# Vision tower with routed experts: first group's split one round later, second expert weights in four transfers, shift products spread over the last group, routing product one slot later

## The chip, the cores and the metric

One core of a Trainium2 chip runs the whole program. The metric is the device time of one execution in microseconds. Five engines take part: TensorE (PE), VectorE (DVE), ScalarE (ACT), GpSimd (POOL) and SyncE (SP), which issues most transfers.

## What is computed

```
h = patches(x) @ W.T + b                 # 64 images, 196 tokens, 768 -> 192
h = h + attention(layernorm(h))          # 12 heads of 16, partial rotary positions
z = layernorm(h); e = argmax(z @ Wg + bg)
h = h + gelu(z @ W1[e] + b1[e]) @ W2[e] + b2[e]   # 4 experts, one per token
```

All of it is float32; scores are made from queries and keys split into three bfloat16 parts each.

## The kernel before

**Two phases.** Phase 1 handles the 64 images in 16 groups (`NG`) of four (`GI`): patch product, layer norm, queries and keys, attention, output product, and the choice of expert. It writes rows and lists of tokens to DRAM. Phase 2 walks 101 tiles of 128 tokens by these lists and runs the chosen expert. The change touches phase 1 alone.

**Tiles, slots, banks.** A group has 784 tokens, held as `NT` = 7 tiles of 112. Attention of one image is a *step* of 12 *slots*, one per head. In a slot PE makes a head's scores for an image ahead (line 691, `s_bank`), which DVE reduces to maxima (line 1043), and the transposed scores of its own image (line 709, `st_bank`), which ACT exponentiates (line 899). `scores(H)` waits for the maximum of head H - 2, because there are two `s_bank`s. Between these, each slot runs *jobs* for the next group (patches 581 and 587, `trH` 602, `qk` 612, `trQ` 623, `V` 633) and for finished images (`trO`, `trN`, `wo`). Tables at the top of the file give the slot of each job, and every engine walks the same list in the same order. Job products go in turn through three PSUM banks, `work`; the turn is counted out ahead by `work_table`, and a product waits until the bank's former content is read.

**Kinds of body.** The program is a prologue, a first body, 14 bodies in a loop, a last body (group 15, which prepares no further group) and a tail. The prologue prepares group 0 in rounds: in round n it makes patch tile n, norms tile n - 1, makes `qk` of tile n - 2 and `trQ` of tile n - 3. ACT copies `trQ` to `qkT` and rounds it to the first part; DVE subtracts (1059), ACT rounds the rest ("mid"), DVE subtracts again (1065, "low"). After "low" the tile is split, and `split_made` counts it. ACT may copy `qk` of tile t only when tile t - 2 is split.

**SP's queue.** For each image, `stack` waits for its last split tile, writes six transfers of parts to DRAM, waits for them, and issues 12 transfers that bring them back as `qst` and `kst`. SP does this in one fixed order with the loads of x (`load_next`), the first expert weights (`prepare_phase2`, first body) and the rows. PE waits for `stacked` at slot 7, where an image's first score is made one step ahead. Two small transfers on ACT's queue (`nT`, line 861, slot 9) carry the maxima into `qst`; PE waits for them (`shifted`) at slot 0 of the next step.

**The last group.** SP loads `w2` (2304 KB) into the memory of x before the last body, ahead of `stack` of the last image. In the last step PE makes eight products "shift" (line 797, 128 by 384) into the two `s_bank`s, one in each of the slots 0 to 7, and DVE adds each to `w1a_sb` and `w1b_sb` (1178, 1179).

**Routing.** For a finished group DVE makes `hot` and `seen` in slots 10 and 11 of step 1; PE multiplies `seen` by two matrices at step 2, slot 0 (lines 677, 678, job "route"), and DVE makes the places at step 2, slot 1 (lines 1024 to 1034, seven dependent operations).

## Time and profile before

| what | value |
|---|---|
| median of three runs | 1822.97 us (1819.29 to 1828.12) |
| the profiled execution, its own time | 1826.15 us |
| its span in the trace | 1824.3 us |
| granted TensorE clock, mean | 0.964 of 2.4 GHz |
| PE busy | 92% of the span |

The profiled execution is 3.2 us above the median of the runs, and 1.85 us of its time lie outside the span. Phase 1 ends near 1337 us in the trace; the tail and phase 2 follow.

### The profile page before, as it was taken

To read this page: it belongs to the slowest core of one execution; us is meant where nothing else is said; L and a number is where in the kernel's file an instruction comes from. 1 tells how busy PE (TensorE), PEld (TensorE's weight loads), DVE (VectorE), ACT (ScalarE), POOL (GpSimd) and SP (SyncE) were. 2 spreads that over 40 slices of the span, in tenths; PEclk is the share of its full clock that TensorE was granted. 3 is DMA by queue.
4 is the path that set the end of the run, shared out by engine and by line. 5 is a ranking of instruction groups with operands and counts; after the bars stand their busy time and mean duration, and the time that the engine had idled before them with its cause. 6 is when DMAs were issued, how large, how long until landed. Compare 5 with 4: busy or idle time off the path is not lost. (4 is left out here: it accounts for less than half of the span.)

```text
span 1824.3 us, 50690 instructions
## 1 busy us (share of the span) xinstructions
PE 1676.2 (92%) x14254; PEld 1389.1 (76%) x14255; DVE 1166.8 (64%) x3765; ACT 826.1 (45%) x1916; POOL 978.1 (54%) x1537
## 2 busy tenths in 40 slices
PE   5699998999999999999999989998939999999999
PEld 4577777777777777778777777776529999999998
DVE  3466876878677677867868767776544444444443
ACT  1365655555455555555556555554312222222222
POOL 4254656556464555646556565562235555555554
PEclk9899999999999999999999999998659999999999
DMA  4454534435344444444434444434011111111111
GB/s 132 107 144 105 142 103 114 124 91 136 94 106 110 102 129 102 125 101 113 127 92 128 102 114 115 94 85 128 1 34 40 44 46 41 43 40 45 42 43 39
DMA packets 170136, 165.23 MB, mean 91 GB/s; under 512 B 122230, under 2 KB 139090, under 8 KB 169802
## 3 DMA queue, kind: packets, MB, share of 16 engines
q1 hardware_dynamic: 153514, 142.33, 31.0%
q0 software_dynamic: 13344, 19.74, 3.8%
q8 instruction: 105, 1.72, 0.4%
q10 hardware_dynamic: 3072, 0.61, 0.2%
q14 instruction: 101, 0.83, 0.2%
HBM read 113.43 MB, written 48.82 MB: 89 GB/s over the span
## 5 line engine op out<-in xcount | busy, mean ns | idle before, releaser
L1043 DVE TENSOR_REDUCE nmax<-s_bank 98x2 f32<-98x392 f32 x768 | 425.5, 562 | 233.6 <-PE s_bank L691 218.2
L899 ACT ACTIVATE prob<-st_bank 98x392 f32<-98x392 f32 x768 | 380.7, 496 | 412.9 <-PE st_bank L709 378.4
L691 PE MATMUL s_bank<-kst,qst 96*98 96x196 bf16 x1536 | 270.0, 259 | 44.1 <-DVE nmax L1043 24.6
L691 PEld LDWEIGHTS s_bank<-kst,qst 96*98 96x98 bf16 x1536 | 164.1, 126 | 144.7 <-DVE nmax L1043 73.1
L709 PE MATMUL st_bank<-qst,kst 98*98 98x196 bf16 x1536 | 257.6, 255 | 7.4 <-DMA qst<-nT 5.7
L1534 ACT ACTIVATE hT<-h_bank 128x768 f32<-128x768 f32 x101 | 81.8, 810 | 338.7 <-PE h_bank L1492 335.5
L1500 PE MATMUL y_bank<-x_sb,hT 128*128 x1212 | 214.1, 327 | 0.9 <-DVE y L1573 0.9
L1262 POOL TENSOR_TENSOR qkT<-qkT,part 96x448 f32<-96x448 f32 x105 | 108.3, 1032 | 194.3 <-ACT part L807 194.3
L1551 DVE TENSOR_SCALAR xn<-got 128x192 f32<-128x192 f32 x202 | 73.2, 403 | 192.8 <-DMA got<-token_rows,row_idx 192.6
L1500 PEld LDWEIGHTS y_bank<-x_sb,hT 128*128 128x128 f32 x1212 | 194.6, 191 | 1.6 <-issue 1.5
L709 PEld LDWEIGHTS st_bank<-qst,kst 98*98 98x98 bf16 x1536 | 157.7, 127 | 37.8 <-issue 24.1
L977 DVE CUSTOM_DVE_ANT_0 junk<-h,wg_sb 112x192 bf16<-112x192 f32 x448 | 181.7, 442 | 0.2
L721 PE MATMUL o_bank<-prob,v_sb 98*17 98x196 f32 x3072 | 174.7, 342 | 0.6 <-ACT prob L899 0.6
L612 PE MATMUL work<-wqk_sb,hnT 96*112 96x384 f32 x448 | 168.9, 500 | 5.6 <-ACT hnT L807 5.6
L1431 POOL DMA_INDIRECT got<-token_rows,row_idx x101 | 115.4, 1142 | 96.4 <-DVE hb L1556 74.9
L1447 POOL DMA_INDIRECT out_dram<-y,out_idx x101 | 105.5, 1044 | 110.1 <-POOL out_idx L1442 82.2
L1487 PE MATMUL h_bank<-xnT,w1a_now 128*128 128x128 f32 x1212 | 153.2, 277 | 1.2 <-ACT xnT L1526 1.2
L1487 PEld LDWEIGHTS h_bank<-xnT,w1a_now 128*128 128x128 f32 x1212 | 149.5, 193 | 2.1 <-ACT xnT L1526 2.0
L581 PE MATMUL work<-wtok_sb,x_sb 128*112 128x192 f32 x672 | 136.6, 341 | 8.8 <-DMA btok_sb<-btok_dram 8.8
L1284 POOL DMA_INDIRECT expert_lists<-tok_now,place_i x112 | 110.9, 991 | 40.9 <-issue 32.7
L587 PE MATMUL work<-wtok_sb,x_sb 128*112 128x192 f32 x672 | 129.2, 329 | 0.0
L1269 POOL TENSOR_TENSOR part<-qkT,part 96x448 bf16<-96x448 f32 x105 | 108.7, 1035 | 28.6 <-ACT part L807 28.2
(133 smaller groups left out, 2923.1 us busy)
## 6 DMA issues: line engine op xcount, KB each, us to landing
x_sb<-xT_dram SPq DMA_DIRECT2D x112, 336.0 KB, 3.4
parts<-part SPq DMA_DIRECT2D x384, 73.5 KB, 2.8
qst<-parts SPq DMA_DIRECT2D x384, 73.5 KB, 2.3
kst<-parts SPq DMA_DIRECT2D x384, 73.5 KB, 2.3
token_rows<-h SPq DMA_DIRECT2D x16, 594.1 KB, 4.7
x_sb<-w_dram SPq DMA_DIRECT2D x1, 2304.0 KB, 10.8
qst<-nT ACTq DMA_DIRECT2D x128, 4.6 KB
expert_lists<-tok_now,place_i POOLq DMA_INDIRECT x112
```

The source lines that it names most:

```text
L581: pe.matmul(bank[0:TP, 0:E], x_sb[:, t, j, :], wtok_sb[:, j, :], start=(j == 0), stop=False)
L587: mm = pe.matmul(bank[0:TP, 0:E], x_sb[:, t, j, :], wtok_sb[:, j, :], start=(j == 0), stop=(j == PJ - 1))
L612: mm = pe.matmul(bank[0:TP, 0:2 * E], hnT[0:KC + c, c, t * TP:(t + 1) * TP], wqk_sb[0:KC + c, c, :], start=(c == 0), stop=(c == 1))
L691: mm = pe.matmul(s_bank[hd % S_BANKS][0:QC, k * TOK:(k + 1) * TOK], qst[0:SK, f, s, k * QC:(k + 1) * QC], kst[0:SK, f, s, :], start=True, ...
L709: mm = pe.matmul(st_bank[hd % 2][0:QC, k * TOK:(k + 1) * TOK], kst[:, i, s, k * QC:(k + 1) * QC], qst[:, i, s, :], start=True, stop=True)
L721: mm = pe.matmul(o_bank[32 * q:32 * q + HD + 1, 0:TOK], v_sb[:, par, 2 * i + k, hd, :], prob[:, prob_of(i, hd), k, :], start=(k == 0), sto ...
L899: act.activation(prob[:, prob_of(i, slot), :, :], st_bank[slot % 2][0:QC, 0:2 * TOK].rearrange("p (k t) -> p k t", k=2), ACT.Exp, scale=fl ...
L977: ins = dve.tensor_tensor_reduce(junk[:, e, :], h2[:, par, t, 0:E], wg_sb[:, e, :], 1.0, 0.0, ALU.mult, ALU.add, logit[:, e, t:t + 1])
L1043: dve.tensor_reduce(nmax[:, :, stack_of(hd)], s_bank[hd % S_BANKS][0:QC, 0:2 * TOK].rearrange("p (k t) -> p k t", k=2), AX.X, ALU.max, neg ...
L1431: pool.indirect_dma_start(out=got[:, par, :], out_offset=None, in_=rows_d, in_offset=bass.IndirectOffsetOnAxis(ap=row_idx[:, par:par + 1]. ...
L1487: pe.matmul(h_bank[par][:, f, k * FT:(k + 1) * FT], w1a_now[:, par, j * 128:(j + 1) * 128], xnT[:, par, 0, :], start=(k == 0), stop=False)
L1500: mm = pe.matmul(y_bank[:, 0:E], hT[:, par, j, :], w2_sb[:, bass.ds(e, 1), j, :].rearrange("p e n -> p (e n)"), start=(j == 0), stop=(j == ...
```

## The change

It has four parts.

1. **Prologue.** The split of a tile ("less", "mid", "low") moves from round t + 3 to round t + 4, and there is one more round (`ROUNDS` = 11). DVE norms tile n - 1 before it takes patch tile n. The first scores of image 0 start in round 8, not 7. DVE's preparation of constants, one block after round 3, is dealt out to rounds 2, 4 and 5.
2. **w2.** The one transfer becomes four, one per step of the last body; the first is issued behind `stack` of the last image.
3. **Shift products.** They become jobs "adjust" of the last body, in slots 2 and 4 of all four steps, and use the `work` banks in turn.
4. **Routing.** "route" moves to slot 1 and "place" to slot 2 of step 2, in every group.

```diff
-ROUTE = ((1, "hot", 10), (1, "seen", 11), (2, "route", 0), (2, "place", 1))
+ROUTE = ((1, "hot", 10), (1, "seen", 11), (2, "route", 1), (2, "place", 2))
...
+ROUNDS = NT + 4
...
-    for n in range(NT + 3):
-        stages = ((("patchA", "patchB", "badd", "bn", "aggr"), n), (("norm", "trH"), n - 1),
-                  (("qk",), n - 2), (("trQ", "mid", "low"), n - 3))
+    for n in range(ROUNDS):
+        stages = ((("norm",), n - 1), (("patchA", "patchB", "badd", "bn", "aggr"), n), (("trH",), n - 1),
+                  (("less", "mid", "low"), n - 4), (("qk",), n - 2), (("trQ",), n - 3))
...
-        out.append(jobs_of(i, not last, done, not (last and i == 3)))
+        jobs = jobs_of(i, not last, done, not (last and i == 3))
+        if last:
+            jobs += [(slot, "adjust", 2 * i + f) for f, slot in enumerate(ADJUST_SLOTS)]
+        out.append(sorted(jobs, key=lambda job: job[0]))
     return out
 
 
-FIRST_SCORES = NT
-WORK_JOBS = ("patchA", "trH", "qk", "trQ", "V", "trO", "trN", "wo", "trM", "route")
+FIRST_SCORES = NT + 1
+ADJUST_SLOTS = (2, 4)
+WORK_JOBS = ("adjust", "patchA", "trH", "qk", "trQ", "V", "trO", "trN", "wo", "trM", "route")
...
+                        if bd.kind == "last":
+                            sp.dma_start(w2_sb[:, i], w2[:, i]).then_inc(loaded2, 16)
...
-                    sp.dma_start(w2_sb, w2).then_inc(loaded2, 16)
...
-                            if bd.kind == "last" and i == GI - 1 and slot < 2 * NE:
-                                shift_w1(slot)
...
-                    wait(pe, shift_added, n - 1)
-                    pe.matmul(s_bank[f][:, 0:HID // 2], shift_of[:, e, :],
+                    bank, written = begin(bd, i, "adjust", n)
+                    pe.matmul(bank[:, 0:HID // 2], shift_of[:, e, :],
                               shift_rows[:, f * HID // 2:(f + 1) * HID // 2],
-                              start=True, stop=True).then_inc(shift_written, 1)
+                              start=True, stop=True).then_inc(written, 1)
...
-                            if n == 3:
-                                prepare_rest()
+                            if n in (2, 4, 5):
+                                prepare_rest(n)
...
-                def prepare_rest():
-
-                    dve.tensor_copy(identb[:, :], ident[:, :]).then_inc(consts_set, 1)
+                def prepare_rest(n):
+
+                    if n == 2:
+                        dve.tensor_copy(identb[:, :], ident[:, :]).then_inc(consts_set, 1)
+                        dve.wait_ge(wqk_ordered, 2)
+                        dve.memset(onT[KC:KC + 1, :, :], 1.0).then_inc(consts_set, 1)
+                    elif n == 4:
+                        prepare_gate()
+                    else:
+                        prepare_shift()
+
+                def prepare_gate():
...
+                def prepare_shift():
...
-                    dve.wait_ge(shift_written, n + 1)
+                    bank, read, _ = reader(bd, i, "adjust", n)
                     half, some = slice(f * HID // 2, (f + 1) * HID // 2), slice(64 * f, 64 * f + 64)
-                    dve.tensor_tensor(w1a_sb[:, e, half], w1a_sb[:, e, half], s_bank[f][:, 0:HID // 2], ALU.add)
-                    dve.tensor_tensor(w1b_sb[some, e, :], w1b_sb[some, e, :], s_bank[f][some, 0:HID // 2],
-                                      ALU.add).then_inc(shift_added, 1)
+                    dve.tensor_tensor(w1a_sb[:, e, half], w1a_sb[:, e, half], bank[:, 0:HID // 2], ALU.add)
+                    dve.tensor_tensor(w1b_sb[some, e, :], w1b_sb[some, e, :], bank[some, 0:HID // 2],
+                                      ALU.add).then_inc(read, 1)
```

DVE in the prologue, the rows after the sums of patch tile 3 (line 920 is the sum of a patch tile, 940 the norm, 1059 and 1065 the two subtractions). Before:

```order
L1059 TENSOR_TENSOR qkT<-qkT,part 96x448
L1065 TENSOR_TENSOR part<-qkT,part 96x4x112
L1153 CAST identb<-ident 128x128
L1154 TENSOR_REDUCE wg_mean<-wg_sb 112x4
L1155 TENSOR_SCALAR wg_mean<-wg_mean 112x4
L1156 TENSOR_TENSOR wg_sb<-wg_sb,wg_mean 112x768
L1159 TENSOR_TENSOR shift_pick<-ident 16x4
...
L1168 MEMSET onT 1x1568
L920 TENSOR_TENSOR h<-work,btok_sb 112x192
L927 BN_STATS stats<-h 112x6
L934 BN_AGGR mv<-stats 112x2
L940 TENSOR_SCALAR hn<-h,mv,rstd 112x192
L1059 TENSOR_TENSOR qkT<-qkT,part 96x448
```

Of the change (lines are six higher for the same operations up to 1071):

```order
L946 TENSOR_SCALAR hn<-h,mv,rstd 112x192
L926 TENSOR_TENSOR h<-work,btok_sb 112x192
L933 BN_STATS stats<-h 112x6
L940 BN_AGGR mv<-stats 112x2
L1065 TENSOR_TENSOR qkT<-qkT,part 96x448
L1071 TENSOR_TENSOR part<-qkT,part 96x4x112
L1169 TENSOR_REDUCE wg_mean<-wg_sb 112x4
L1170 TENSOR_SCALAR wg_mean<-wg_mean 112x4
L1171 TENSOR_TENSOR wg_sb<-wg_sb,wg_mean 112x768
L946 TENSOR_SCALAR hn<-h,mv,rstd 112x192
L926 TENSOR_TENSOR h<-work,btok_sb 112x192
```

The norm stands ahead of the sum of the next patch tile, the subtractions stand behind a later patch tile, and only the three operations on `wg` still stand between tile 0's subtractions and the next norm.

PE at step 2 of a group in the loop, from the transposed scores of slot 0. Before:

```order
L709 MATMUL st_bank<-qst,kst 98x196 x2
L677 MATMUL work<-seen,tri 112x4
L678 MATMUL work<-seen,ones 112x4
...
L581 MATMUL work<-wtok_sb,x_sb 112x192 x3
...
L691 MATMUL s_bank<-kst,qst 98x196 x2
L709 MATMUL st_bank<-qst,kst 98x196 x2
```

Of the change, from the same place:

```order
L715 MATMUL st_bank<-qst,kst 98x196 x2
L587 MATMUL work<-wtok_sb,x_sb 112x192 x3
...
L697 MATMUL s_bank<-kst,qst 98x196 x2
L715 MATMUL st_bank<-qst,kst 98x196 x2
...
L683 MATMUL work<-seen,tri 112x4
L684 MATMUL work<-seen,ones 112x4
...
L727 MATMUL o_bank<-prob,v_sb 17x196 x8
```

The two products stand behind the patch product and slot 1's scores, and directly ahead of the products of slot 1 with `v_sb`.

SP at the last body (`x_sb<-w_dram` is w2). Before:

```order
L495 DMA kst<-parts 16x2352
L533 DMA x_sb<-w_dram 128x4608
L490 DMA parts<-part 192x1x196 x6
L495 DMA qst<-parts 16x2352
```

Of the change, behind the last image's `stack`:

```order
L500 DMA kst<-parts 16x2352
L523 DMA x_sb<-w_dram 128x1152 x3
L554 DMA token_rows<-h 112x7x194
L523 DMA x_sb<-w_dram 128x1152
L554 DMA token_rows<-h 112x7x194
```

Nothing of w2 stands ahead of the last parts any more; three quarters follow one another without a wait between them.

## Rows read from the trace of the kernel before

**Rows 1.** Stretches: length, busy time of the engines, TensorE clock, DMA share, GB/s.

```profile
150.00:1150.00 1000.00, 943.24 (x8367) 750.81 (x8368) 742.06 (x2480) 564.14 (x1377) 572.85 (x912) 0.99 0.45 112
1271.70:1279.40 7.70, 7.57 (x47) 5.55 (x48) 4.40 (x19) 2.91 (x7) 0.00 (x0) 0.50 0.23 65
1279.40:1294.40 15.00, 13.31 (x111) 9.78 (x109) 10.25 (x39) 7.00 (x17) 2.79 (x4) 0.72 0.01 2
1294.40:1320.50 26.10, 25.52 (x122) 12.40 (x122) 14.30 (x48) 7.03 (x16) 6.32 (x9) 0.57 0.01 1
```

**Rows 2.** Waits of PE over the whole span: total us, times, longest.

```profile
PE work L602 <- DVE hn L940: 21.0, 7, 7.8
PE work L677 <- DVE seen L1000: 19.3, 15, 6.1
```

**Rows 3.** Timeline of the prologue: start, us, engine, line, [idle before, releaser].

```profile
14.67 1.19 PE L587 MATMUL work<-wtok_sb,x_sb 128*112 128x192 f32 x6
...
35.32 1.36 DVE L1168 MEMSET onT<- 1x1568 f32 x1 [0.38 <-issue]
38.21 0.58 PE L602 MATMUL work<-ident,hn 112*96 112x112 f32 x2 [7.81 <-DVE hn L940]
44.40 0.62 DVE L1065 TENSOR_TENSOR part<-qkT,part 96x448 bf16<-96x448 f32 x1 [0.64 <-ACT part L807]
46.42 0.37 PE L602 MATMUL work<-ident,hn 112*96 112x112 f32 x2 [2.32 <-DVE hn L940]
53.09 0.37 PE L602 MATMUL work<-ident,hn 112*96 112x112 f32 x2 [2.67 <-DVE hn L940]
```

**Rows 4.** Timeline: SP's first parts, PE's first transposed scores, PE's later wait.

```profile
45.18 3.88 SPq L490 DMA_DIRECT2D parts<-part  x6
86.52 0.56 PE L709 MATMUL st_bank<-qst,kst 98*98 98x196 bf16 x2 [1.17 <-DMA qst<-nT]
151.12 0.42 PE L691 MATMUL s_bank<-kst,qst 96*98 96x196 bf16 x2 [2.04 <-DMA kst<-parts]
```

**Rows 5.** Timeline around the routing product of one group.

```profile
199.84 0.33 PE L677 MATMUL work<-seen,tri 112*112 112x4 f32 x2 [0.94 <-DVE seen L1000]
200.31 1.02 DVE L1043 TENSOR_REDUCE nmax<-s_bank 98x2 f32<-98x392 f32 x2
201.27 0.33 PE L691 MATMUL s_bank<-kst,qst 96*98 96x196 bf16 x2
206.95 0.37 DVE L940 TENSOR_SCALAR hn<-h,mv,rstd 112x192 f32<-112x192 f32 x1
207.90 0.36 PE L602 MATMUL work<-ident,hn 112*96 112x112 f32 x2
```

**Rows 6.** The last body's timeline, and two lines of the page's DMA issues.

```profile
1232.93 3.83 SPq L490 DMA_DIRECT2D parts<-part  x6
1248.91 0.58 SPq L533 DMA_DIRECT2D x_sb<-w_dram  x1
1253.75 1.50 ACTq L861 DMA_DIRECT2D qst<-nT  x2
1261.72 0.56 PE L709 MATMUL st_bank<-qst,kst 98*98 98x196 bf16 x2 [4.54 <-DMA qst<-nT]
1271.75 0.56 PE L691 MATMUL s_bank<-kst,qst 96*98 96x196 bf16 x2 [2.27 <-DMA kst<-parts]
1295.70 0.56 DVE L1178 TENSOR_TENSOR w1a_sb<-w1a_sb,s_bank 128x384 f32<-128x384 f32 x1 [0.90 <-PE s_bank L797]
1295.81 0.91 PE L797 MATMUL s_bank<-shift_rows,shift_of 16*128 16x384 f32 x2
1304.86 1.64 PE L797 MATMUL s_bank<-shift_rows,shift_of 16*128 16x384 f32 x2
...
kst<-parts SPq DMA_DIRECT2D x384, 73.5 KB, 2.3
...
x_sb<-w_dram SPq DMA_DIRECT2D x1, 2304.0 KB, 10.8
```

More of the change, by code:

```diff
@@ L293, in build @@
         pick_step = sem("pick_step")
-        shift_written = sem("shift_written")
-        shift_added = sem("shift_added")
         rows_stored = [sem(f"rows_stored{p}") for p in range(2)]
@@ L527, in run, with wait_x_read @@
                             stack(g + 1, i - 1)
-                def load_w2():
+                def wait_x_read():
                     b, n = Body("mid", NG - 2, 0).bank(GI - 1, "patchA", NT - 1)
                     sp.wait_ge(work_read[b], n + 1)
-                    sp.dma_start(w2_sb, w2).then_inc(loaded2, 16)
                 def load_next(bd, i, t):
@@ L556, in _ @@
                 run(Body("mid", NG - 2, 0))
-                load_w2()
+                wait_x_read()
                 run(Body("last", NG - 1, 1))
@@ L561, in _ @@
                 sp.wait_ge(rows_stored[1], 16 * (NG // 2 + 1))
-                sp.wait_ge(loaded2, 16)
+                sp.wait_ge(loaded2, 16 * GI)
             @block.tensor
@@ L749, in do_jobs @@
                             route(bd, i, bd.finished(i, "route")[0])
+                        elif job == "adjust":
+                            shift_w1(bd, i, arg)
                 def run(bd):
@@ L753, in run @@
                     if bd.kind == "prologue":
-                        for n in range(NT + 3):
+                        for n in range(ROUNDS):
                             do_jobs(bd, 0, n, 0)
@@ L787, in run, with shift_w1 @@
                                 pv(image - 1, (i - 1) % GI, bd.parity if i else 1 - bd.parity, 2)
-                def shift_w1(n):
+                def shift_w1(bd, i, n):
                     e, f = n // 2, n % 2
@@ L873, in run @@
                     if bd.kind == "prologue":
-                        for n in range(NT + 3):
+                        for n in range(ROUNDS):
                             do_jobs(bd, 0, n, 0)
@@ L1080, in do_jobs @@
                             norm(bd, arg)
-                        elif job == "trQ" and bd.kind == "prologue":
+                        elif job == "less":
                             first_less_hi(bd, i, arg)
@@ L1096, in do_jobs @@
                             places_of(bd, i)
+                        elif job == "adjust":
+                            add_shift(bd, i, arg)
                         elif job == "negmax":
@@ L1101, in run @@
                     if bd.kind == "prologue":
-                        for n in range(NT + 3):
+                        for n in range(ROUNDS):
                             do_jobs(bd, 0, n, 0)
@@ L1129, in run @@
                             do_jobs(bd, i, slot, image, late=True)
-                            if bd.kind == "last" and i == GI - 1 and slot < 2 * NE:
-                                add_shift(slot)
                 dve.memset(o_bank[:, :], 0.0).then_inc(o_cleared, 1)
@@ L1166, in prepare_rest, with add_shift @@
                     dve.tensor_tensor(one_at[:, :], ident[:, 0:1], ident[:, 64:65], ALU.add).then_inc(pick_step, 1)
-                    dve.wait_ge(wqk_ordered, 2)
-                    dve.memset(onT[KC:KC + 1, :, :], 1.0).then_inc(consts_set, 1)
                 dve.wait_ge(wtok_loaded, 32)
-                def add_shift(n):
+                def add_shift(bd, i, n):
                     e, f = n // 2, n % 2
```

## Prediction

> **What bounds the kernel now.** I read the busy times of stretches first [rows 1], then PE's waits [rows 2], then the timeline at three places: prologue [rows 3, 4], routing product [rows 5], last body [rows 6]. In the long middle PE is busy 943 of 1000 us [rows 1]. It sets the pace there, and at most about 5% is idle. Phase 2 isn't touched. So the change can act at three places: what PE waits for before its first transposed scores at 86.52 [rows 4], what it waits for around the routing product, and the last group. The reader is to see that PE's waits carry the name of what came last, and that behind each name stands a queue: DVE's order in the prologue, SP's order behind `stack`.
>
> **Prologue.** PE waits 21.0 us in seven waits for `hn` [rows 2]. The longest is 7.81, in front of 38.21, while DVE works through its block of constants, which ends with the memset at 35.32 to 36.68 [rows 3]. Later rounds show the regular form: from 46.42 to 53.09 a round takes 6.67, with 2.67 of waiting in it, so PE's own work is 4.0 per round. The wait comes from the order on DVE: subtractions, then the patch sum, then the norm. With the norm first it needs only statistics of the round before, and the transposes of `hn` can follow the patch products at once.
>
> What counts is when tile 1 is split, for this opens SP's queue: the subtraction at 44.40 ends at 45.02, SP's first parts go at 45.18 [rows 3, 4]. In the change this split comes in round 5, a round later. I follow the rounds from 15.9, the end of patch tile 1 [rows 3]. `hn` of tile 0 is ready then. Round 2 waits for `hn` of tile 1, held up by the copies of round 1, and ends near 21.5. Rounds 3 and 4 run at 4.0 to 4.8 each, to 29.2 to 31. DVE has the `wg` operations (about 2.1) in front of round 5's norm, so that norm ends at 33 to 34.5. The patch sum with its statistics (1.1), subtraction (0.6 to 0.9), ACT's rounding (0.6) and subtraction (0.6), with three hand-overs, take it to 36.3 to 37.8. That is 7.2 to 8.7 earlier; I take 8. The cover: `one_at` and the shift constants are needed much later, and the memset of `onT` now stands where DVE waits for the patch products.
>
> PE itself would come to 86.52 about 13 us earlier: seven later rounds are shorter, no round runs at half clock as at 38.21 (0.58 for a pair that takes 0.37 [rows 3]), and the later start of the scores costs nothing because they'd have to wait for `stacked` anyway. But it can't keep all of it. By SP's fixed order six passes of `stack` (16 us each at most [rows 6]), the loads of x and of the first expert weights lie one behind the other between 45.18 and 151.12, and fill this time. At 151.12 PE already waits 2.04 for `kst` [rows 4]. So from there on the gain is what SP gained: 8, plus about 1 from a gate on a load of x that PE no longer holds shut, less 0.5 for a longer wait that may slow the clock. **Term 1: -8.5** (bounds -6, -11; all 13 if SP's passes get shorter).
>
> **Routing.** 19.3 us in 15 waits for `seen`, of which the 6.1 is in the tail, where only few jobs remain and a slot later is no time later. 13.2 is left for 14 groups [rows 2]. It looks like a gain of 0.94 per group. The timeline says otherwise [rows 5]. Without the wait PE starts its patch product at 198.9 instead of 200.2 and is through at 200.0. Next are scores of head 6, which wait for the maximum of head 4. DVE makes this one behind `seen` and a residual: the pair of maxima at 200.31 gives the first near 200.85. So the scores start at 200.9 instead of 201.27; then come the routing products themselves, 0.38, and slot 1's `v_sb` products start where they did. The wait changes its name from `seen` to `nmax`. On DVE the places, about 1.8 us of seven dependent operations, filled the time in which it waited for the scores of head 7; now they stand behind that maximum, so all behind them is some 0.85 later. The norm that ended at 207.32 then ends at 208.2, and its transposes, at 207.90 [rows 5], lose 0.4 in the groups where nothing catches it. **Term 2: +0.5 in all**, between -13 (all waits vanish) and +6 (0.4 in each of 15).
>
> **w2.** Before, w2 goes at 1248.91 ahead of the last image's parts, needs 10.8, and two waits of PE follow: 4.54 for `nT` up to 1261.72, and 2.27 for `kst` up to 1271.75 [rows 6]. Behind them the clock is at 1.2 GHz: 0.50 over 1271.7 to 1279.4 and 0.72 over the step after that [rows 1]. In the change the last pass of `stack` starts at 1248.9. A pass took 16.0 (1232.93 to 1248.91), the last transfer lands 2.3 after its issue [rows 6]: 1267.2. `nT` of the next step meets only parts, and PE goes on at about 1257.2 (1261.72 less 4.54) instead of 1261.72.
>
> **Shift products.** Eight of them; one takes PE 0.91 at full clock and 1.64 at half; DVE's two additions are 0.56 each or a little less [rows 6]. Two go into each step. Steps 0 and 1 get about 2.0 each, by DVE, which is busy nearly throughout there. PE then reaches slot 7 of step 1 at 1257.2 + 2 + 6 + 2 = 1267.2, together with `kst`: the four products are paid for by the time in which PE would have waited. Against 1271.75 that is 4.5 gained. Slots 7 to 11 took 7.7 at 1.2 GHz; with the clock up I take 5.0: 1272.2. Here a new collision stands: three quarters of w2 follow right behind the last `kst`, 8.1 us by the rate of the whole (3/4 of 10.8), so until about 1273, and rows of a group and the last quarter behind them. `nT` of step 2 is issued near 1269. Before, `nT` issued at 1253.75 under w2 let PE start only at 1261.72, about when w2 was through. I take 1.5 us of waiting: step 2 starts at 1273.7. It took 15.0 with the clock at 0.72; at full clock some 11.5, and 2.0 for its two products: 1287. Step 3 took 26.1, PE busy 25.5 of it [rows 1]. Six of its eight products leave, 9.4 at the 1.57 that one costs PE from start to start at half clock: 16.7, to 1304. Against 1320.5: **term 3: -16.5**. From then on, the tail's chain is the same. Bounds: if step 2 runs at half clock throughout (15.0 and two products of 1.6: 18) and waits 4 for `nT`, the end is at 1311.4, -9; if no clock is lost in either step, 12 for step 3, -24.
>
> On the collision the Trainium skill has a rule, page "DMA: Bandwidth & Descriptors", section "Queues, rings and completion order": a transfer engine takes its queues in turn, packet by packet, so a small transfer on ScalarE's queue doesn't wait for all of SyncE's bytes. By it `nT` would be 1.5 us earlier and the term 18. The trace doesn't agree well: `nT` needed 8 us under w2.
>
> **The sum.** -8.5 + 0.5 - 16.5 = -24.5. The profiled execution would take 1826.15 - 24.5 = 1801.6. The runs' median is 3.2 lower than that execution, so for a median 1822.97 - 24.5 = 1798.5.
>
> **Rivals.**
> *The routing waits vanish wholly.* Term 2 is -13. It needs `nmax` of head 4 to come early enough, against [rows 5]. 1785.
> *w2's quarters only move the stall.* `nT` of step 2 waits until w2 and the rows are through, 4 to 5 us, and the clock falls for steps 2 and 3. Term 3 is -9 or less, the sum -17: 1806. Speaks for it: 1261.72. Against: only 3/4 of the bytes, and no parts in the way.
> *The start's gain is lost in SP's queue.* The rounds stay at 6.7 because ACT's copy of `qk`, which waits for the split two tiles back, becomes the last wait. Then the split one round later costs more than the order gives, term 1 is 0 to -2: 1806.
> *Slower.* The places on DVE, 1.8 us between the maxima of heads 7 and 8, are passed on to PE in full. If each of 15 groups lost over 2.2 us (24.5 + 9 divided by 15), the kernel would be slower by over 0.5%. At 2.5: +37.5 instead of +0.5, 1835. Against it: DVE is busy 742 of 1000 [rows 1] and catches up within some slots; only 0.58 lie between norm and transposes at 207.9, though.
>
> **How the numbers follow.** 0.5% (9 us) is about what a measurement of this kernel can tell from no change. My forecast, terms 1 and 3 as worked out and a small term 2: 0.60. Routing in full: 0.08. Quarters move the stall: 0.12. Start lost: 0.10. Both of the last two, with a loss in routing, near no change: 0.06. Slower: 0.04. All but the last two are faster by over 9 us, with some part of the two weak cases falling short: faster 0.86, same 0.10, slower 0.04. The range holds the forecast with its bounds, the two weak cases and most of the routing case: 1784 to 1814.
>
> **What would show it.** Right: no wait of over 3 us for `hn` in the prologue, SP's first parts near 37, first transposed scores near 73, and then waits for `kst` of some us in the first body. PE's waits for `seen` gone in the loop, with waits for `nmax` grown by nearly as much. In the last body no `nT` wait in front of step 1, shift products of 0.9, the end of step 3 some 16 us nearer to its start. Wrong: the period of a group in the loop more than 0.5 us off in either direction, a `nT` wait of over 3 us in front of step 2, or first parts later than 41.

## The result, and the profile after

| | median of 6 runs | lowest to highest |
|---|---|---|
| kernel before | 1823.35 us | 1819.29 to 1829.87 |
| changed kernel | 1841.81 us | 1838.84 to 1844.71 |

The ratio is 1.0094, 95% interval 1.0069 to 1.0119: the change makes the kernel slower, by 18.5 us. The prediction was 1798.5 us, in a range of 1784 to 1814, with a chance of 0.04 for slower. It was wrong. The changed kernel's profiled execution took 1839.32 us; its span is 1837.4 us, 13.1 longer than the 1824.3 of before. That is less than 18.5 because the profiled execution of before took 2.8 us more than the median of its runs, and that of the changed kernel 2.5 us less. The ratios of the experiments leave out executions in a slow state, of either kernel, among them one of e14's six (2567.73 us, at a mean clock of 0.60).

The waits of PE over the whole span of the changed kernel (total us, times, longest) answer to [rows 2]:

```profile
PE s_bank L697 <- DVE nmax L1049: 39.7, 84, 1.9
...
PE work L648 <- DVE h L926: 17.3, 13, 1.4
...
PE s_bank L697 <- DMA kst<-parts: 8.9, 4, 4.8
...
PE work L683 <- DVE seen L1006: 6.2, 1, 6.2
...
PE work L608 <- DVE hn L946: 5.6, 4, 2.0
```

The waits for `hn` fell from 21.0 to 5.6 us and those for `seen` from 19.3 to 6.2, as forecast. Two names took over. Waits for `nmax` grew to 39.7 us in 84 waits (before: 24.6 in 67), which I expected. A name that before did not have is there too: a wait of the slot 3 transposes (`trO`, L648) for the patch sum `h`, 1.4 us in 13 groups. That one I did not see.

**Prologue.** Rows that answer to [rows 3, 4]: PE's longest wait for `hn`, SP's first parts, PE's first transposed scores.

```profile
32.53 0.37 PE L608 MATMUL work<-ident,hn 112*96 112x112 f32 x2 [2.04 <-DVE hn L946]
...
35.30 3.23 SPq L495 DMA_DIRECT2D parts<-part  x5
...
67.96 0.89 PE L697 MATMUL s_bank<-kst,qst 96*98 96x196 bf16 x4 [4.76 <-DMA kst<-parts]
...
71.24 0.53 PE L715 MATMUL st_bank<-qst,kst 98*98 98x196 bf16 x2
```

Parts at 35.30 (before 45.18) and transposed scores at 71.24 (before 86.52). Between them stands a wait of 4.76 for `kst`, and a second one, of 3.32, follows at 141.86: SP's queue takes over as the bound.

**Routing.** PE at the same place as [rows 5], the first group of the loop:

```profile
191.65 0.37 PE L697 MATMUL s_bank<-kst,qst 96*98 96x196 bf16 x2 [1.02 <-DVE nmax L1049]
...
192.03 0.28 PE L683 MATMUL work<-seen,tri 112*112 112x4 f32 x2
192.17 0.34 PE L684 MATMUL work<-seen,ones 112*112 112x4 f32 x2
...
196.91 0.53 PE L648 MATMUL work<-ident,oT 128*98 128x128 f32 x3 [1.42 <-DVE h L926]
```

The scores at 191.65 answer to 201.27 of before, so the changed kernel is 9.6 us ahead here. The next transposes wait 1.42 us. DVE and POOL at this place, one group later:

```profile
271.38 0.15 DVE L1030 TENSOR_TENSOR start<-work,places 112x4 f32<-112x4 f32 x1
...
272.44 0.17 DVE L1039 TENSOR_SCALAR tok_now<-tok_now 112x7 int32<-112x7 int32 x1
272.64 0.91 DVE L1040 CAST place_i<-place 112x7 int32<-112x7 f32 x1
273.47 0.34 DVE L926 TENSOR_TENSOR h<-work,btok_sb 112x192 f32<-112x192 f32 x1
```

```profile
272.50 1.03 POOL L1277 TENSOR_TENSOR qkT<-qkT,part 96x448 f32<-96x448 f32 x1 [2.05 <-ACT part L813]
```

The patch sum at 273.47 stands behind the seven operations of the places. The last of these, a cast of 7 columns, took 0.91 us and not the 0.17 of its neighbour: it ended at 273.55, 0.02 after POOL's addition. In 13 groups either the cast or the int32 addition in front of it is as long, and ends as close behind POOL's.

**Last body.** Stretches of 6 us (length, busy us of PE, weight loads, DVE, ACT, POOL, then the TensorE clock, DMA share, GB/s), which answer to [rows 1]:

```profile
1260.00:1266.00 6.00, 4.74 (x51) 2.93 (x54) 5.72 (x21) 3.07 (x8) 0.00 (x0) 0.92 0.29 66
1266.00:1272.00 6.00, 5.88 (x32) 4.38 (x24) 2.57 (x10) 1.29 (x4) 0.00 (x0) 0.50 0.43 111
1272.00:1278.00 6.00, 5.41 (x31) 2.92 (x32) 3.47 (x13) 1.75 (x4) 1.08 (x2) 0.50 0.84 255
...
1284.00:1290.00 6.00, 6.00 (x41) 4.08 (x42) 4.94 (x23) 2.82 (x8) 0.00 (x0) 0.50 0.01 2
...
1326.00:1332.00 6.00, 5.89 (x35) 4.22 (x33) 0.58 (x3) 2.21 (x7) 0.00 (x0) 0.50 0.01 3
```

The two stalls of [rows 6] are gone, PE is busy nearly throughout, and its clock is at 1.2 GHz (0.50) from 1265.1 to the end of the body. Before, it came back twice, from 1267.5 to 1270.9 and from 1287.9 to 1298.2.

**Where 13.1 us come from.** I cut both spans at the same rows. Up to the scores at 191.65 (201.27): -9.6. From there to the first scores of the last body at 1255.16 (1246.17): +18.6. From these to its last value products at 1332.48 (1319.02): 77.3 against 72.9, +4.5. The rest: -0.4. Forecast were -8.5 for the first, +0.5 for the second and -16.5 for the third.

### The profile page after: what moved, and what is told of

It is laid out like the page before. It is cut to its first block and busy times, and to the rows that moved or that the text cites. A ratio compares the mean times of both kernels' runs of the same rounds, so it can differ in the third digit from the quotient of the medians.

```text
span 1837.4 us, 50694 instructions
## 1 busy us (share of the span) xinstructions
PE 1684.0 (92%) x14254; PEld 1391.4 (76%) x14255; DVE 1172.2 (64%) x3765; ACT 827.7 (45%) x1916; POOL 980.0 (53%) x1537
## 5 line engine op out<-in xcount | busy, mean ns | idle before, releaser
L697 PE MATMUL s_bank<-kst,qst 96*98 96x196 bf16 x1536 | 272.8, 261 | 63.1 <-DVE nmax L1049 39.7
```

The source lines that it names most:

```text
L697: mm = pe.matmul(s_bank[hd % S_BANKS][0:QC, k * TOK:(k + 1) * TOK], qst[0:SK, f, s, k * QC:(k + 1) * QC], kst[0:SK, f, s, :], start=True, ...
```

## The experiments

Two measures are used beside the ratios. The *period* is the time from one routing product to the next inside one pair of bodies, where no edge of the loop lies between; over the 18 kernels, 108 of 126 such periods lie within 0.05 us of their kernel's median, which is the value given; 17 of the others are 0.1 to 3.2 us longer, one is 0.6 shorter (in e9 all lie within 0.3). Across an edge of the loop it is anywhere from 77.3 to 84.7 us, whichever the kernel, so small differences can't be read from a whole run. The *last body* is the time between the two rows named above. It comes from one profiled execution of each kernel. Kernels whose last bodies have the same jobs in the same order differ by 0.9 us (changed kernel, e2, e8, e9, e10, e18: 76.6 to 77.5) and by 1.1 (before, e1, e3: 71.7 to 72.9).

### The routing: which part, and why

**e1_route_only.** The kernel before with the one line of the routing.

```diff
-ROUTE = (..., (2, "route", 0), (2, "place", 1))
+ROUTE = (..., (2, "route", 1), (2, "place", 2))
```

> The kernel before with one line changed: the routing product in slot 1 instead of 0 and the places in slot 2 instead of 1. Theory A (the loss of the changed kernel is the routing move: its period of a group rose from 75.6 to 77.2 us, because the transposes of slot 3 now wait about 1.4 us for a work bank whose reader stands behind the places on DVE): some 1.6 us in each of 14 groups, +22 us, a waits row of PE for DVE's residual add of about 17 us. Theory B (the routing move is harmless, as my prediction had it, and the period rose for another reason, such as the later start of the pipeline from the prologue): within 6 us of the kernel before.

Measured: ratio 1.0099 (1.0068 to 1.0129), period 77.24 (before 75.59), the wait for `h` 18.5 us in 14. Theory A holds; by the ratio the loss is 18 us (12 to 24).

**e2_all_but_route.** The changed kernel without that line.

> The changed kernel with the routing product and the places back in slots 0 and 1. Theory A: the period of a group is 75.6 us again, the prologue's gain of 9.6 us is kept, the last body's loss of 4.7 us is kept: about 5 us faster than the kernel before. Theory B: the period stays at 77.2 us and the kernel is some 15 us slower than before.

Measured: 0.9963 (0.9938 to 0.9988), 6.7 us faster than before; period 75.59, last body 76.7. Theory A holds. Rows of this kernel at the routing product:

```profile
266.18 0.37 PE L697 MATMUL s_bank<-kst,qst 96*98 96x196 bf16 x2 [0.32 <-DVE nmax L1049]
...
267.68 0.33 PE L683 MATMUL work<-seen,tri 112*112 112x4 f32 x2 [0.96 <-DVE seen L1006]
...
272.44 0.49 PE L648 MATMUL work<-ident,oT 128*98 128x128 f32 x3
```

From the first row to the transposes it is 6.26 us, with no wait at the end. In the changed kernel it is 273.94 - 266.28 = 7.66.

**e4_place_behind_sum.** The changed kernel; inside a slot DVE makes the patch sum ahead of the places.

```diff
-ORDER = ("maxima", "route", "v", "make", "finish", ...)
+ORDER = ("maxima", "v", "make", "route", "finish", ...)
```

> The changed kernel with another order of DVE's jobs inside a slot: the places stand behind the patch sum of slot 2 instead of ahead of it. The routing product and the places keep their new slots. If the loss per group comes from the work bank that the patch sum gives back late (theory A in its narrow form), PE's waits for the residual add, 17 us, are gone, and the period of a group falls from 77.2 to about 76: some 16 us faster than the changed kernel, so some 2 us slower than the kernel before. If the loss comes from DVE's places delaying all that follows on DVE (maxima, residuals), wherever they stand in the slot, the waits only change their name and the kernel stays some 15 us slower than before.

Measured: 1.0062 (1.0036 to 1.0087), period 77.10. The wait for the bank fell to 0.19, and a wait for the norm took its place:

```profile
272.28 0.53 PE L648 MATMUL work<-ident,oT 128*98 128x128 f32 x3 [0.19 <-DVE h L926]
...
276.24 0.40 PE L608 MATMUL work<-ident,hn 112*96 112x112 f32 x2 [0.45 <-DVE hn L946]
```

So the wait's name was not its cause. The places now stand between the sum and its statistics, and the norm is late instead. With `route` the edit also moves `hot` and `seen` behind the jobs of `make` in their slots. In this order the two last operations of the places no longer met POOL's addition (0.17 us each), but one of the first five did:

```profile
L1033 DVE TENSOR_TENSOR place<-seen,start 112x28 f32<-112x28 f32 x11 | 4.8, 434 | 0.4
```

It took 0.43 us against 0.19 in the changed kernel. So only 0.25 us of collision is left here, and the period is 1.09 above that of e8 (next) all the same. By this estimate, 1.09 less 0.25, places behind the sum cost some 0.8 by their order.

**e8_place_slot1.** The changed kernel with the places in slot 1, right behind the routing product.

> The changed kernel with the places back in slot 1; the routing product stays in its new slot 1. DVE's order is then that of the kernel before, but the work banks take the new turn. Theory A (the loss per group is the places in front of the patch sum of slot 2): the period of a group is 75.6 us, or up to 75.9 because the transposes of slot 3 may still wait 0.2 to 0.4 us for the bank that the patch sum gives back; 16 to 22 us faster than the changed kernel, so about 5 us faster than before. Theory B (the bank turn alone costs the 1.6 us): the period stays near 77.2 us.

**e9_route0_place2.** The routing product in slot 0, the places in slot 2.

> The changed kernel with the routing product back in slot 0; the places stay in slot 2. The work banks are then in the old turn, but DVE has the new order. Theory A (places in front of the patch sum): the name of PE's wait changes, to the norm's result, but the period is some 76.6 to 77.2 us, and the kernel is 10 to 18 us slower than before. Theory B (bank turn): no wait of the slot 3 transposes for a work bank, period 75.6, about 5 us faster than before.

Measured: e8 0.9985 (0.9959 to 1.0011), period 76.01, with 0.19 of waiting for the bank. Theory A holds but for 0.42 us that the turn keeps. e9 1.0069 (1.0045 to 1.0093), period 76.72 to 77.01. Theory A holds here too, with another name than it gave: PE waits for the patch sum in front of a patch product (6.3 us in 10 waits), not for the norm. The routing product of e8, of e9 and of the changed kernel, two in a row of one body pair:

```profile
349.47 0.28 PE L683 MATMUL work<-seen,tri 112*112 112x4 f32 x2
425.47 0.28 PE L683 MATMUL work<-seen,tri 112*112 112x4 f32 x2
```

```profile
355.39 0.33 PE L683 MATMUL work<-seen,tri 112*112 112x4 f32 x2 [0.94 <-DVE seen L1006]
432.14 0.33 PE L683 MATMUL work<-seen,tri 112*112 112x4 f32 x2 [0.93 <-DVE seen L1006]
```

```profile
348.86 0.28 PE L683 MATMUL work<-seen,tri 112*112 112x4 f32 x2
426.08 0.28 PE L683 MATMUL work<-seen,tri 112*112 112x4 f32 x2
```

The parts add up: the routing product's place costs 0.42 per group (75.59 to 76.01), the places' slot 1.2 more (75.59 to 76.75, or 76.01 to 77.24).

**e18_cast_slot3.** Of what the 1.2 is made. The changed kernel, with the last two of the seven operations (the int32 addition and the cast) in slot 3.

```diff
-ROUTE = (..., (2, "route", 1), (2, "place", 2))
+ROUTE = (..., (2, "route", 1), (2, "place", 2), (2, "cast", 3))
```

> The changed kernel with the places split: their two last operations, the int32 addition and the cast, go to slot 3; the first five stay in slot 2 in front of the patch sum. In slot 2 of the changed kernel one of the two took 0.91 or 1.02 us instead of 0.17, and ended 0.02 to 0.03 us after POOL's 1.03 us addition. Theory C (this collision with POOL is the larger part of what the places cost, 0.75 of 1.2 us per group): the period of a group falls from 77.24 to between 76.2 and 76.6 us, 9 to 14 us faster than the changed kernel, near the kernel before. Theory Q (what counts is only that the places stand in slot 2, and the norm behind them is late by their number): the period falls by less than 0.4 us, to 76.9 or more.

Measured: 0.9997 (0.9976 to 1.0017), period 76.07. Theory C holds, and more than that: nothing is left of the 1.2. Mean durations of the two operations (group's line, engine, operation, count, then busy us and mean ns) over 350 to 1200 us of the changed kernel, and then of this one:

```profile
L1039 DVE TENSOR_SCALAR tok_now<-tok_now 112x7 int32<-112x7 int32 x11 | 7.0, 634 | 1.0
L1040 DVE CAST place_i<-place 112x7 int32<-112x7 f32 x11 | 5.6, 508 | 0.4
```

```profile
L1033 DVE CAST place_i<-place 112x7 int32<-112x7 f32 x11 | 1.9, 171 | 0.4
L1032 DVE TENSOR_SCALAR tok_now<-tok_now 112x7 int32<-112x7 int32 x11 | 1.8, 160 | 0.0
```

Together they took 1.14 us against 0.33: 0.81 of collision per group, and the two operations themselves are the rest. That the other five stand in front of the patch sum costs 0.06 us (76.01 to 76.07). In e8 the two operations took 0.17 us each as well.

### The prologue and the last body

**e3_prologue_only.** The kernel before with the new prologue alone.

> The kernel before with the new order of the prologue alone (norm first, subtractions a round later, constants in three parts). If the prologue's gain of 9.6 us, seen at group 1 of the changed kernel, is carried through all groups: 9.6 us faster. If it is given back later, in the loop or in front of the last body, because SP's order of transfers and not PE sets the time there: 0 to 4 us faster.

Measured: 0.9923 (0.9897 to 0.9949), 14 us faster (9 to 19). The gain is carried through. The profiled execution is at the first group's routing product at 195.64 (before 199.84); of nine other kernels with the new prologue and the old routing it is there between 190.2 and 196.3. Last body 71.7.

**e7_prologue_w2** adds the quarters to it, **e10_prologue_shift** the shift products two per step.

> The new prologue and the second expert weights in quarters; the routing and the shift products as before. It stands beside the kernel with the prologue alone (ratio 0.9923). Theory A (the quarters take away the two stalls of the last body, 3.95 us for the next image's layout and 3.02 us for its stack there, and nothing comes in their place): 5 to 7 us faster than the prologue alone, 20 us faster than the kernel before. Theory B (where the stalls go, PE runs on at 1.2 GHz, so the clock takes back what the stalls gave): within 3 us of the prologue alone, with a granted clock of 0.50 in most of steps 1 to 3 of the last body.

> The new prologue and the shift products two per step in a work bank; the routing and the second expert weights in one piece as before. Theory A (it is the shift products in step 0 that slow the last body, because DVE, 11.5 of 12.4 us busy there, must add them and hands its quotient to PE 1.06 us late): PE's wait for the quotient in step 0 is 1.06 us, its clock falls to 1.2 GHz behind it, and the kernel is 4 us or more slower than the prologue alone, whose ratio was 0.9923. Theory B (products in steps 0 and 1 lie in the time in which PE waits for transfers, as my prediction had it): 4 us faster than the prologue alone.

Measured: e7 0.9909 (0.9877 to 0.9941), last body 67.4. e10 0.9956 (0.9923 to 0.9988), last body 76.6, wait for the quotient (`on`, the attention output divided by its sum, line 953 in e2) 1.06, clock 0.50 behind it. With both (e2) it is 76.7. So in the last body the quarters alone gain 4.3 us, less than theory A of e7 said, the spread products cost 4.9, and with them the quarters gain nothing. The ratios of whole runs are too wide for these differences: those of e3, e7 and e10 overlap. In e7 a wait for the layout came back, one step later, as the rival of the prediction had it (chance 0.12):

```profile
1264.05 0.56 PE L713 MATMUL st_bank<-qst,kst 98*98 98x196 bf16 x2 [3.54 <-DMA qst<-nT]
```

**e13_w2_late.** As e7, but `w2` in one piece, issued in the last step, once its first transposed output (that of the image before) has been read.

```diff
+    b, n = Body("last", NG - 1, 1).bank(GI - 1, "trO", 0)
+    sp.wait_ge(work_read[b], n + 1)
+    sp.dma_start(w2_sb, w2).then_inc(loaded2, 16)
```

> New prologue; routing and shift products as before; the second expert weights in one piece, loaded only when the last image's first transposed output has been read. With quarters the wait for the stack of the last image went (3.02 to 0.43 us) but the wait for the next image's layout moved to step 2 (3.54 us). If that wait is due to the quarters on the queue, it is gone here, and the last body takes 63 to 65 us instead of 67.4: 2 to 4 us faster than with the quarters. If it is due to the rows of a group that are stored at the same place, the wait stays and the time is that with the quarters.

Measured: 0.9905 (0.9876 to 0.9934), the same as e7 in whole runs; last body 64.2, 3.2 less than e7; no wait for `nT`. The issues of `nT` for step 2, in e7 (with three of the quarters on SP's queue ahead of it; the rows of a group followed at 1255.14 and the last quarter at 1255.70) and then in e13 (with the transposed scores that use it):

```profile
1252.87 2.23 SPq L521 DMA_DIRECT2D x_sb<-w_dram  x3
...
1257.26 1.54 ACTq L865 DMA_DIRECT2D qst<-nT  x2
```

```profile
1269.36 1.54 ACTq L870 DMA_DIRECT2D qst<-nT  x2
...
1272.08 0.37 PE L718 MATMUL st_bank<-qst,kst 98*98 98x196 bf16 x2
```

6.8 us from issue to use behind the quarters (1257.26 to 1264.05); at most 2.7 without them (1269.36 to 1272.08). The bytes on SP's queue held up the small transfer on ACT's. Which of them is not wholly settled: in e7 the rows went out 2.1 us ahead of `nT`, in e13 (at 1264.64) 4.7 us ahead, so with the quarters the rows had moved away too.

**e11_no_adds and e12_small_products.** Why the clock falls: DVE's additions, or the products.

```diff
 e11
-dve.tensor_tensor(w1a_sb[:, e, half], w1a_sb[:, e, half], bank[:, 0:HID // 2], ALU.add)
-dve.tensor_tensor(w1b_sb[some, e, :], w1b_sb[some, e, :], bank[some, 0:HID // 2],
+dve.tensor_tensor(w1b_sb[some, e, 0:8], w1b_sb[some, e, 0:8], bank[some, 0:8],
 e12
-pe.matmul(bank[:, 0:HID // 2], shift_of[:, e, :],
+pe.matmul(bank[:, 0:8], shift_of[:, e, :],
...
```

In e12 DVE still adds at full size, one column repeated. In e11, and in e15, the first expert weights lack nearly all of their shift; in e12 they get a wrong one.

> The changed kernel with the routing in its old slots, and with DVE's additions of the shift products nearly left out: of each pair of 0.56 us additions only eight columns of one are added, so the first expert weights lack their shift. Whole products stay on PE. Theory D (the last body got 4.9 us longer because DVE, busy 11.5 of 12.4 us in step 0, hands PE its quotient 1.06 us late and the clock falls behind this wait): the wait goes, the clock stays up in most of the last body, and from its first scores to the last value products it takes about 67 us instead of 76.7. Theory P (the products themselves, 16 rows by 384 columns in fp32, are what the clock falls after; in step 3 of the kernel before it fell in the midst of them, with PE busy throughout): the wait goes and the clock falls all the same, at 0.50 for most of the stretch; over 73 us.

> The changed kernel with the routing in its old slots, and with the shift products cut from 384 columns to eight, while DVE still makes every addition at full size, from one column that is repeated; the first expert weights get a wrong shift. Theory P (the products pull the clock down): the clock stays up for most of the last body, which takes 67 us or less instead of 76.7, even though DVE still hands over its quotient late. Theory D (DVE's late quotient is the cause): the wait of 1.06 us stays, the clock falls behind it, and only the products' own time is saved, 8 times 1.5 us: some 65 us only if PE was the bound all along, so the granted clock decides, not the length: 0.50 throughout by D, over 0.75 on average by P.

**e15_neither** cuts both. **e16_steps_2_3** has the whole products, four each in steps 2 and 3.

> The changed kernel with the routing in its old slots, both with the shift products cut to eight columns and with DVE's additions nearly left out, so the first expert weights lack their shift. With one of the two cut, the clock stayed at 0.50 from 15 us into the last body to its end, with either. If each alone is enough to bring it down, it is up here for a good part, as without any products (0.76 to 1.00 in several stretches of step 1 to 3), and the last body takes some 52 to 56 us. If the clock stays at 0.50 here as well, products and additions are not the cause, but what is left of the change: the quarters of the second expert weights, the turn of the work banks or the missing stall.

> The changed kernel with the routing in its old slots, and with the eight shift products four each in steps 2 and 3 (slots 2, 4, 6, 8), none in steps 0 and 1 where DVE is full. If what costs is work that is put on a full DVE in step 0, steps 0 and 1 run as with the quarters alone: no wait of 1.06 us for the quotient, the clock back up in step 1, and the last body takes 65 to 68 us instead of 76.7. If products anywhere ahead of step 3 hold the clock down from there on, it is at 0.50 from step 2 on and the last body takes 68 to 72 us.

| kernel | last body | ratio | clock |
|---|---|---|---|
| e2, products in steps 0 to 3 | 76.7 us | 0.9963 | 0.50 from 1245.7 (10.0 us into the body) to the end |
| e11, no additions | 71.3 | 0.9951 (0.9914 to 0.9989) | the same, from 1250.6 (16.8 into it) |
| e12, small products | 69.5 | 0.9924 (0.9889 to 0.9959) | the same, from 1248.3 (9.9) |
| e15, neither | 65.4 | 0.9887 (0.9851 to 0.9923) | the same, from 1261.4 (15.0) |
| e16, in steps 2 and 3 | 74.4 | 0.9893 (0.9841 to 0.9946) | 0.50 from 1262.3 (13.4) to 1265.7, and from 1276.0 to the end |

As causes of the low clock both theories fall. In e11 the late quotient was gone and the clock fell; in e12 next to nothing was left of the products and it fell; in e15 both were cut, and it fell too and stayed down. Each has a share in the time, though: the additions 5.4 us (e11) and the size of the products 7.2 (e12), together 11.3 (e15). The clock fell 9.0 to 10.2 us into the body with the additions, except in e4 (15.2), and 15.0 and 16.8 us into it without them. PE's wait for the quotient in e2 and then in e11:

```profile
1244.43 0.51 PE L657 MATMUL work<-ident,on 98*96 98x98 f32 x4 [1.06 <-DVE on L953]
```

```profile
1241.64 0.52 PE L657 MATMUL work<-ident,on 98*96 98x98 f32 x4 [0.15 <-DVE on L953]
```

In every kernel without such jobs ahead of step 3 (before, e1, e3, e7, e13, e14, e17) the clock came back at least once; e16, with none ahead of step 2, had it back in step 1. With jobs from step 0 on it stayed down in nine of ten kernels. The tenth is e18, where it was back for 3.4 us:

```profile
1269.20:1272.60 3.40, 2.23 (x29) 1.31 (x28) 3.37 (x12) 1.51 (x4) 0.54 (x2) 1.00 0.44 118
```

So with these jobs the clock stayed down nearly always here, but not by necessity. The expectation of e15 named three things that are left: the quarters, the turn of the banks and the missing stall. The quarters are not needed: e10 has none and ran at 0.50 from 1245.6 to its end, and e7 has them and the clock came back. The turn of the banks and the missing stall stand untested. One stretch of e15 (12 us) and two of e13 behind their first fall:

```profile
1264.00:1276.00 12.00, 11.93 (x76) 7.83 (x74) 7.45 (x32) 4.81 (x12) 0.00 (x0) 0.50 0.85 259
```

```profile
1259.20:1265.20 6.00, 5.65 (x58) 4.63 (x58) 4.80 (x16) 2.82 (x6) 0.94 (x2) 0.72 0.46 122
1265.20:1271.20 6.00, 4.81 (x58) 3.52 (x50) 5.31 (x26) 2.82 (x8) 0.00 (x0) 1.00 0.43 116
```

Why it rose in e13 and not in e15 stays open: the rows show PE busy 11.93 of 12 us in e15, at 0.50 throughout. What it costs can be estimated: with hardly any shift work left the body of e15 takes 65.4 us, 14.4 more than that of e14 (below), whose clock was at 0.50 for 13.6 of its 51.0 us. The two also differ in how `w2` is loaded. e16's expectation missed as well: the clock came back in step 1 as it said, but a wait of 4.03 for `nT` came in front of step 2, with the clock at 0.50 from within that wait on, and the body took 74.4 us, above both of its ranges.

**e14_shift_in_tail.** As e13, with all eight products out of the last body: three ahead of the tail's routing product, five behind it, over four banks, and the additions behind the tile table.

> As the kernel with the late second expert weights, and all eight shift products moved out of the last body, to where PE waits 6.15 and 21.2 us for the end of the routing: three ahead of the last routing product, five behind it, DVE's additions behind the tile table. Step 3 loses eight products that took 13 us at half clock. DVE's additions end some 4 us later than the last list lands, if each pair takes 1.1 us, and hold phase 2 up by that. So 6 to 12 us faster than with the late weights alone, more if the products are also what brings the clock down in step 3. If the additions hold up phase 2 by as much as step 3 gains, no change.

**e17_tail_shift_only.** The kernel before with this one thing.

> The kernel before with one thing changed: the shift products in the tail, three ahead of its routing product, five behind, with DVE's additions behind the tile table. The version with the new prologue and the late second weights too had a ratio of 0.983, its last body took 51 us (64.2 with the products in step 3), and its phase 2 began about 4 us later against the routing product. If the parts add up: step 3 13 us shorter, phase 2 4 us later, so 9 us faster than before; the two stalls of the last body, for the layout and the stack, stay. If the clock was the larger part of the gain and the stalls pull it down again, 5 us.

Measured: e14 0.9829 (0.9773 to 0.9886), the lowest ratio of all, 31 us (21 to 42) under before, from five executions. Its last body takes 51.0 us: 13.2 less than e13. The clock is at 1.00 in step 3, which in every kernel with products there ran at 0.50 for the most part:

```profile
1279.90:1285.90 6.00, 4.54 (x49) 3.32 (x44) 3.68 (x17) 3.62 (x10) 0.00 (x0) 1.00 0.01 2
1285.90:1291.90 6.00, 5.38 (x68) 3.65 (x71) 3.85 (x23) 4.72 (x13) 4.11 (x5) 1.00 0.33 51
1291.90:1297.90 6.00, 4.19 (x50) 2.93 (x42) 2.88 (x14) 2.16 (x6) 3.00 (x4) 1.00 0.85 344
```

From the routing product to phase 2's first transposes it takes 26.2 us (1309.03 to 1335.21), 3.4 more than e13's 22.8; forecast 4. I put this down to the additions, which end at 1325.8, but it was not tested apart. e17: 0.9926 (0.9887 to 0.9965), 14 us faster (6 to 21); last body 60.2 against 72.9; both stalls stayed (1.58 and 5.54). That fits theory A, 9 us, and lies above theory B's 5.

## Why the prediction was wrong

**Term 1, the prologue (-8.5), held.** First parts at 35.30 (forecast near 37), transposed scores at 71.24 (near 73), no wait for `hn` over 2.04, and `kst` as the bound. Its size is known only roughly: at the routing product it is -9.6 at the rows compared above, -3.6 to -9.6 over ten other kernels, and e3 is 14 us faster (9 to 19), which is past the bound of -11 in its middle.

**Term 2, the routing (+0.5), failed; it was +18 to +24.** One part of the step was right: the wait for `seen` turns into one for `nmax`, and slot 1's value products start where they did (3.37 us behind the row before in e2, 3.40 in the changed kernel). Two things were missing or mis-sized in what I wrote of the places, that all behind them is 0.85 later and costs 0.4 here and there:
- *The turn of the work banks.* The routing product takes a work bank one use later, so `trO` of slot 3 gets the bank that the patch sum of slot 2 gives back, not one read in slot 1. That and the pair's new place cost 0.42 us per group (e8).
- *POOL.* In slot 2 the two last operations of the places meet POOL's 1.03 us addition. Those two with the collision cost 1.17 us per group (e18), 0.81 of it the collision; the order of the other five alone, which I priced, costs 0.06. Other orders of the same seven have other prices: behind the patch sum (e4) they cost 1.09 more than in slot 1, with only 0.25 of collision.

Together 1.65 us per period. If every one of 14 groups lost that, it would be 23, an estimate, since only periods inside a pair can be read. Measured are 18.6 between the two profiled executions (21.8 but for one period of before, which took 78.80 and not 75.59), 18 (12 to 24) with the routing alone (e1), and 24 between e2 and the changed kernel by their ratios, 0.9963 and 1.0094. My own sign of being wrong, a period more than 0.5 us off, is there. The prediction had a rival of this kind, places passed on to PE, at 0.04, and set its point at 2.2 us per group. With term 3 on the other side 1.65 was enough. The forecast priced DVE's new order, and put the turn of the banks and POOL at nothing.

**Term 3, `w2` and the shift products (-16.5), failed; it was +4.5.** The last body was to take 72.9 - 16.5 = 56.4 us and took 77.3. The stalls did go, and `nT` of step 2 did not stall. But the step "with the clock up I take 5.0", and all steps behind it, put the clock's fall down to the stalls. I had `nT` of step 2 issued near 1269, 23 us into the last body; it went out 33 us into it (1287.99 - 1255.16). The clock fell without them and stayed down, for over 66 us (e2). The products are not paid for by the time in which PE would have waited, as PE at 1.2 GHz no longer waits: the quarters' gain of 4.3 is gone with the products spread (76.7 and 76.6 us with and without them). Neither of the two things that I suspected for the clock is needed for it to fall and stay down (e15), and the cause stays open. Shown is only that products spread over steps 0 to 3 cost 4.9 us (e10 against e3), and that a gain of 13 was to be had by taking them out of the body (e14, e17).

Two smaller slips in the sums changed nothing: PE is idle for 5.7% of the long middle, not 5, and the working given for the lower bound of term 3 comes to about -21, not -24.

**The rule on queues.** The Trainium skill, page "DMA: Bandwidth & Descriptors", section "Queues, rings and completion order", has a transfer engine take its queues in turn, packet by packet. I had read from it that `nT` would be hardly held up. The trace of e7 does not agree with that reading: 6.8 us from issue to use, against at most 2.7 in e13. In the changed kernel PE came too late to notice: `nT` of step 2 went out at 1287.99, 13 us behind the last quarter (1275.01).

**The collision.** The Trainium skill, page "SBUF — State Buffer", section "Who interferes with whom", says that a cast or `tensor_scalar` of DVE in a 2-port mode and a GpSimd operation take the shared port pair for a whole instruction each, and the later one blocks. The trace agrees: 0.91 us for a cast of 0.17, ended 0.02 us after POOL's. In which mode the cast ran, no run shows. Had I laid POOL's row beside DVE's new slot, most of that +1.17 per group could have stood in the forecast.

## What to carry to other kernels

When a job moves by a slot, look at three things beside its own wait: which bank each later job gets in the new turn, what reads that bank and when, and what POOL does on its side at the new time. Ask of a wait what stands in front of the operation that ends it, for an edit that removes the name can leave the time nearly as it is (e4: 77.24 to 77.10). Work that fits nowhere on a busy engine's path belongs where this engine already waits for something else: the eight products cost 13 us in the last body (their low clock included), and 3.4 in the tail (e13, e14).

## What the runs showed of the hardware

- A DVE operation on 7 columns took 0.91 to 1.02 us instead of 0.17 beside a 1.03 us `tensor_tensor` of POOL (changed kernel, e1, e9), and a `tensor_tensor` of DVE on 28 columns 0.38 to 0.49 instead of 0.19 (e4); POOL's own duration stayed at 1.02 to 1.06.
- TensorE stayed at 1.2 GHz for 66 us and more with PE busy 96% of them (e2, 63.7 of 66 us from 1247.7), and was back at 2.4 GHz in e13 at 1264.0, at the end of a stretch of 6 us in which PE was busy 5.65.
- With the quarters of `w2` and a group's rows on SP's queue, a small transfer on ACT's queue came into use 4 us later after its issue than without the quarters (e7 against e13: 6.8 against at most 2.7).
- Periods that cross an edge of the loop took 77.3 to 84.7 us, where 108 of 126 inside a pair repeat within 0.05 (75.59 in the kernel before).
